# Cross-attention on eight cores: chunks 1 and 2 normalised with queries as rows, small groups scored apart, values computed in place

**Profile.** The page is one execution under the profiler, slowest core; times in us unless marked ns, Lnnn a source line. Parts: engine busy times, 40 slices in busy tenths (PEclk is TensorE's granted clock), DMA queues, the critical chain, the costliest instruction groups (busy, mean ns, idle before and its releaser), DMA issues.

```text
span 52.3 us, 1424 instructions; the slowest of 8 cores (51.1 to 52.4 us)
## 1 busy us (share of the span) xinstructions
PE 44.5 (85%) x618; PEld 32.6 (62%) x618; DVE 26.5 (51%) x54; ACT 15.6 (30%) x29; POOL 9.1 (17%) x22
## 2 busy tenths in 40 slices
PE   2998999539999999999989879879999869999800
PEld 2997546337999547677845238668878637747300
DVE  2930014808350992349589104824279895890420
ACT  0180004095600008000910424799680020212100
POOL 5900013009680000000000000050508400000000
PEclk9999999999999999999999999999999999999997
DMA  0499999999999999996522003257650000000032
GB/s 0 85 270 171 216 283 322 317 300 345 279 302 353 338 337 317 372 327 194 161 100 64 0 8 25 47 87 241 58 64 0 0 0 13 0 6 0 0 142 109
DMA packets 3322, 8.17 MB, mean 156 GB/s; under 512 B 514, under 2 KB 1445, under 8 KB 3317
## 3 DMA queue, kind: packets, MB, share of 16 engines
q1 hardware_dynamic: 3093, 7.92, 52.6%
q10 hardware_dynamic: 224, 0.18, 1.6%
HBM read 7.52 MB, written 0.33 MB: 150 GB/s over the span
## 4 chain that ended last, share of the span: by engine, by line
PE 57%; DMA 17%; DVE 7%; ACT 5%; issue 4%; SPq 3%
DMA wk<-in_wk 17%; PE ps_t L291 6%; PE ps_t L300 5%; PE ps_p L271 5%; PE ps_p L311 5%; PE ps_o L402 4%; PE ps_p L318 4%; PE ps_t L433 3%; DVE pT L645 2%; DVE q_pad L631 2%; PE ps_p L393 2%; PE ps_t L402 2%; PE ps_s L342 2%; PE ps_s L412 2%; PE ps_s L335 2%
## 5 line engine op out<-in xcount | busy, mean ns | idle before, releaser
L739 POOL COPY v_pad<-v_all 120x128 f32<-120x128 f32 (+1 forms) x6 | 1.4, 274 | 20.7 <-DMA v_all<-v_b 20.7
L291 PE MATMUL ps_t<-cc,wkh 128*128 128x154 f32 x24 | 3.6, 302 | 1.2 <-ACT wkh L556 1.1
L439 PE MATMUL ps_s<-zeros 128*128 128x128 bf16 x38 | 3.6, 283 | 1.0 <-DVE zeros L659 1.0
L291 PEld LDWEIGHTS ps_t<-cc,wkh 128*128 128x128 f32 x24 | 3.2, 190 | 1.6 <-issue 1.3
L251 PE MATMUL ps_o<-xq 128*128 128x320 f32 (+1 forms) x12 | 4.0, 457 | 0.2
L439 PEld LDWEIGHTS ps_s<-zeros 128*128 128x128 bf16 x38 | 3.5, 132 | 1.0 <-DVE zeros L659 1.0
L733 POOL COPY wkh<-wk 128x256 f32<-128x256 f32 x4 | 3.3, 849 | 3.9 <-DMA wk<-in_wk 3.9
L657 DVE COPY wkh<-wk 128x256 f32<-128x256 f32 x4 | 2.3, 622 | 2.5 <-DMA wk<-in_wk 2.5
L631 DVE TENSOR_REDUCE q_pad<-ps_s 128x8 f32<-128x616 f32 (+1 forms) x4 | 2.4, 655 | 2.1 <-PE ps_o L335 1.3
L612 DVE SCALAR_TENSOR_TENSOR kx<-ps_t,half_of,spread_of 128x240 f32<-128x240 f32 x6 | 2.3, 460 | 1.9 <-PE ps_t L300 1.9
L251 PEld LDWEIGHTS ps_o<-xq 128*128 128x128 f32 (+1 forms) x12 | 2.0, 188 | 1.8 <-DMA xq<-in_xq 0.9
(11 more groups left out here) (109 smaller groups left out, 94.9 us busy)
## 6 DMA issues: line engine op xcount, KB each, us to landing
wks<-in_wks SPq DMA_DIRECT2D x2, 640.0 KB, 12.5
wv<-in_wv SPq DMA_DIRECT2D x2, 640.0 KB, 14.5
wvs<-in_wvs SPq DMA_DIRECT2D x2, 640.0 KB, 17.5
wk<-in_wk SPq DMA_DIRECT2D x2, 384.0 KB, 9.6
xq<-in_xq SPq DMA_DIRECT2D x2, 288.0 KB, 5.1
cc<-in_cc SPq DMA_DIRECT2D x1, 512.0 KB, 8.0
wk<-in_wk SPq DMA_DIRECT2D x2, 256.0 KB, 9.0
wo<-in_wo SPq DMA_DIRECT2D x2, 160.0 KB
```

Of the source, the lines that this page charges most:

```text
L291: nc.tensor.matmul(key_columns(c, 0, N_TXT), k_weights(0, k, c), cT[:, k, 0:B * N_TXT].rearrange("p (b t) -> p b t", b=B), start=(k == 0), ...
L439: nc.tensor.matmul(ps_s[:, 0, 0:128], zeros[:, :], zeros[:, :], start=True, stop=True)
```

**Old kernel.**

- device time, median of 3: 54.93 us (54.08 to 55.65)
- profiled execution, span of the slowest core: 52.4 us
- TensorE busy: 44.5 us (85%)
- VectorE busy: 26.5 us (51%)
- ScalarE busy: 15.6 us (30%)
- GpSimd busy: 9.1 us (17%)
- granted TensorE clock, mean by core: 0.992 to 1.000

**Computes.**

```python
q = heads(x @ to_q_w)                       # x 16 x 128 x 320, 20 heads of 16
# context 16 x 128 x 512, tokens: 77 text, 4 object, 4 others, 43 image
for g in (text, object, others, image):     # each with its own key and value weights
    p = softmax(q @ heads(ctx[g] @ k_w[g]).T / 4)   # a softmax of its own
    out += merge(p @ heads(ctx[g] @ v_w[g]))
return out @ to_out_w + to_out_b + x
```

**Change tried.** Text and image keys of chunks 0 and 1 come first and chunk 2's later. Chunk 0 keeps the old course (transposed maxima, sums, inverses, division). For chunk 1, VectorE, GpSimd and ScalarE compute maxima, subtraction, exponentials, sums and the logarithm of the sums on the scores that have queries as rows; maximum and logarithm together go into the queries' padding, so that the exponentials of the turned scores come out normalised. Chunk 2 isn't scored a second time: its probabilities are finished with queries as rows and transposed. Object and other tokens are scored for all heads in one block of six products. Batch 1's keys are permuted so that the second value tile comes out with its rows where `v_pad` wants them; no values pass through a DMA. The weights of the small groups' values load ahead of the large ones'. Constants are made on the core. All tiles of PSUM become slices of one. Chunk 1's and 2's heads and outputs come first, and chunk 0's last. The core of it, with the lines that went left out:

```diff
+UNITS = ((0, 0), (0, 1), (1, 0), (1, 1), (2, 0))
 SLOTS = STRIPS * STRIP
 EB = 2 * B
 Q_B = STRIPS * STRIP
 Q_E = B * Q_B + HD
+GROUPS = ((0, N_TXT), (N_TXT, N_IP))
+N_FIRST = 128 - N_TXT
+N_A = 128
+N_LEFT = B * N_TXT - N_A
+PLACES = (((0, N_TXT), (N_TXT, N_IP), (N_BIG, N_OBJ), (N_BIG + N_OBJ, N_OTH)),
+          ((N_LEFT, N_TXT - N_LEFT), (N_LEFT + N_SML, N_IP), (N_LEFT, N_OBJ), (N_LEFT + N_OBJ, N_OTH)))
+BLOCK = N_SML * HP * B
+N_SETS = NC * 2
...
+            def small_scores():
+                for c in range(NC):
+                    for b in range(B):
+                        keys = k_small[:, c * B + b, :, :] if c < 2 else k_small2[:, b, :, :]
+                        to = view(small_at[:, c * BLOCK + b:], (B * HP, N_SML), (B, HP))
+                        mm = nc.tensor.matmul(to, qu[c][:, b, :], keys, start=True, stop=True)
+                mm.then_inc(s_small, 1)
...
+            def scores(*units):
+                for e in range(2):
+                    if units[0] < 4:
+                        pe.wait_ge(k_out[UNITS[units[0]][0]], e + 1)
+                    for b in range(B):
+                        i = e * B + b
+                        for j in range(2):
+                            for n in units:
+                                c, rows = UNITS[n][0], strip_of(n, j)
+                                keys = kn[rows, b, :] if c == 2 else kx[rows, e, c, b, 0:N_BIG]
+                                mm = nc.tensor.matmul(scores_at(n)[:, j, i * S:i * S + N_BIG], qs[c][rows, i, :], keys,
+                                                      start=True, stop=True)
+                                if i == EB - 1 and j == 1:
+                                    mm.then_inc(s_done[n], 1)
+            def turned_scores_of(c):
                 for e in range(2):
                     for b in range(B):
+                        i = e * B + b
                         for j in range(2):
+                            for n in (2 * c, 2 * c + 1):
+                                rows = strip_of(n, j)
+                                keys = kp[rows, e, c, :] if b else kx[rows, e, c, 0, :]
+                                mm = nc.tensor.matmul(turned_scores(n)[:, j, i * S:(i + 1) * S], keys,
+                                                      qt[c][rows, i, :], start=True, stop=True)
+                mm.then_inc(t_done[c], 1)
...
+            def turn_last():
+                for j in range(2):
+                    for i in range(EB):
+                        mm = nc.tensor.transpose(last_turned[:, j, i * S:(i + 1) * S], p_3[:, j * EB + i, :], ident[:, :])
+                mm.then_inc(turned_2, 1)
...
+            for part in range(2):
+                for c in range(2):
+                    pe.wait_ge(wk_set[c], 1 + part)
+                    text_keys(c, (2 * part, 2 * part + 1))
+            for part in range(2):
+                for c in range(2):
+                    pe.wait_ge(wk_set[c], 3 + part)
+                    image_keys(c, (2 * part, 2 * part + 1))
+            turn_queries(1)
+            pe.wait_ge(qs_out[0], 1)
+            pe.wait_ge(ind_out, 1)
+            scores(0, 1)
+            turn_queries(2)
+            pe.wait_ge(wk_set[2], 1)
+            pe.wait_ge(qs_out[1], 1)
+            text_keys(2, range(KC))
+            pe.wait_ge(k_out[0], 2)
+            pe.wait_ge(s_max[0], 1)
+            scores(2, 3)
+            pe.wait_ge(wk_set[2], 2)
+            image_keys(2, range(KC))
+            pe.wait_ge(qs_out[2], 1)
             pe.wait_ge(c_small, 2)
             for g in range(2):
                 pe.wait_ge(w_ks[g], 16)
+                mm = small_part(g, wks, ks_at)
             mm.then_inc(ks_done, 1)
+            pe.wait_ge(k_out[2], 1)
+            for g in range(2):
+                pe.wait_ge(w_vs[g], 16)
+                mm = small_part(g, wvs, vs_at)
+            mm.then_inc(vs_done, 1)
             pe.wait_ge(ks_out, 1)
+            pe.wait_ge(selk_set, 1)
+            pe.wait_ge(s_max[1], 1)
             small_keys()
+            pe.wait_ge(s_out[0], 1)
+            scores(4)
+            pe.wait_ge(k_small_out, 2)
+            pe.wait_ge(qu_set, 3)
+            small_scores()
+            pe.wait_ge(vs_out, 1)
             pe.wait_ge(w_v[0], 16)
+            values_a(range(KC // 2))
+            pe.wait_ge(s_out[1], 1)
+            pe.wait_ge(row_small, 1)
+            turn_maxima(0)
+            values_a(range(KC // 2, KC))
+            pe.wait_ge(m_out[0], 1)
+            pe.wait_ge(sub_small, 1)
+            pe.wait_ge(small_keys_set, 4)
+            pe.wait_ge(kp_set, 1)
+            turned_scores_of(0)
+            pe.wait_ge(cv_set, 3)
             pe.wait_ge(w_v[1], 16)
             values_b(range(KC))
+            pe.wait_ge(sel_set, 2)
+            small_sums()
+            pe.wait_ge(p_exp[0], 2)
+            pe.wait_ge(sub_2, 2)
+            pe.wait_ge(sums_set, 2)
+            sum_groups()
+            pe.wait_ge(z_row, 2)
+            turn_maxima(1)
+            pe.wait_ge(z_inv, 1)
+            spread_inverses()
+            pe.wait_ge(m_out[1], 1)
             pe.wait_ge(va_out, 2)
+            pe.wait_ge(vb_out, 2)
+            turned_scores_of(1)
+            pe.wait_ge(norm_2, 5)
             pe.wait_ge(p_norm, 1)
+            turn_last()
+            pe.wait_ge(p_exp[1], 2)
+            for b in range(B):
+                heads_of(1, b)
+            pe.wait_ge(p_exp[2], 1)
             heads_of_last()
             pe.wait_ge(w_o, 64)
+            for b in range(B):
+                pe.wait_ge(ot_out[1], 1 + b)
+                output(1, b)
+            pe.wait_ge(ot_out[2], 1)
             output_of_last()
             pe.wait_ge(p_norm, 2)
             for b in range(B):
                 heads_of(0, b)
             for b in range(B):
+                pe.wait_ge(ot_out[0], 1 + b)
                 output(0, b)
...
+            def scores_out(n):
+                act.wait_ge(s_done[n], 1)
+                nc.scalar.activation(s_1[:, n - 2, :, :], score_blocks(n),
+                                     ACT.Copy).then_inc(s_out[n - 2], 1)
+            def first_exponentials(n):
+                act.wait_ge(s_sub[n - 2], 2)
+                flat = s_1[:, n - 2, :, :].rearrange("p i k -> p (i k)")
+                nc.scalar.activation(flat, flat, ACT.Exp, scale=SCALE).then_inc(s_exp[n - 2], 1)
...
+            def values_out(at, b, rows, done):
+                for to, of in in_slots(v_pad[rows, b, :, :], at[rows, :]):
+                    copied = nc.scalar.activation(to, of, ACT.Copy)
+                copied.then_inc(done, 1)
...
+            first_exponentials(2)
+            first_exponentials(3)
+            act.wait_ge(sub_small, 1)
+            nc.scalar.activation(p_small[:, :], p_small[:, :], ACT.Exp, scale=SCALE).then_inc(exp_small, 1)
+            maxima_out(0)
+            act.wait_ge(cleared, 1)
             act.wait_ge(va_done, 1)
+            values_out(va_at, 1, slice(64, 128), va_out)
+            for n in range(2):
+                exponentials(n)
+            act.wait_ge(sub_2, 2)
+            nc.scalar.activation(p_2[:, :, :].rearrange("p i k -> p (i k)"), p_2[:, :, :].rearrange("p i k -> p (i k)"),
+                                 ACT.Exp, scale=SCALE).then_inc(exp_2, 1)
+            for n in range(2):
+                act.wait_ge(s_sum[n], 2)
+            act.wait_ge(sum_small, 1)
+            nc.scalar.activation(view(z_g[:, 0, 1, 0, :], (NC * 2 * HP * B, 2), (1, 2 * HP * B)),
+                                 view(z_g[:, 0, 1, 0, :], (NC * 2 * HP * B, 2), (1, 2 * HP * B)), ACT.Ln).then_inc(z_log, 1)
             act.wait_ge(vb_done, 1)
+            act.wait_ge(va_out, 1)
+            values_out(vb_at, 1, slice(0, N_TXT), vb_out)
+            values_out(vb_at, 0, slice(64, 128), vb_out)
             maxima_out(1)
+            act.wait_ge(vb_out, 2)
+            values_out(va_at, 0, slice(0, N_TXT), va_out)
             exponentials(2)
             exponentials(3)
+            act.wait_ge(turned_2, 1)
+            nc.scalar.activation(pT[:, 4, :, :, :].rearrange("p j n q -> p j (n q)"), last_turned, ACT.Copy).then_inc(p_exp[2], 1)
...
+            maxima_in_queries(0)
+            maxima_in_queries(1)
+            maxima_of_copy(2)
+            maxima_of_copy(3)
+            dve.wait_ge(k_small_done, 1)
+            nc.vector.tensor_tensor(k_small[:, :, :, :], view(ks_turned, (N_SML, 2 * B), (1, N_SML), (0, HP)),
+                                    view(id_block[:, :], (0, 2 * B), (0, N_SML), (1, HP)), ALU.mult).then_inc(k_small_out, 1)
+            nc.vector.tensor_tensor(k_small2[:, :, :, :],
+                                    view(ks_turned[0:XC[2], 2 * B * N_SML:], (N_SML, B), (1, N_SML), (0, HP)),
+                                    view(id_block[0:XC[2], :], (0, B), (0, N_SML), (1, HP)), ALU.mult).then_inc(k_small_out, 1)
+            dve.wait_ge(s_done[4], 1)
+            maxima_of(4, [score_blocks(4, g) for g in range(2)])
```

(172 more changed lines are left out.)

534 lines of the change are left out of this document (186 added, 348 removed).

**Effect.** The edit cost 2.2% of the run time.

The changed kernel took 55.5 us (median of 4 runs, 54.87 to 56.74) against 54.53 us (54.08 to 55.65, a fourth run beside the three of the 54.93 us). The ratio of 1.0216, 95% interval 1.0131 to 1.0301, is taken over the fast runs alone, those within 1.5% of a kernel's fastest and with neither die behind the other. The kernel is slower, clear of the noise, where 53.1 us had been forecast; whether by more or less than 2% these runs leave open. The profiled execution took 56.74 us and was slower on one of its cores than the other three, so it serves here to show where the time goes; the other three have the same pattern in a weaker form (slowest cores of 52.9 to 53.7 us at mean clocks of 0.929 to 0.935). In the runs listed by core in this study, the device time was mostly 1.8 to 2.0 us above the span of the slowest core.

What follows compares the result with a forecast made beforehand. TensorE was taken to bound the kernel between the keys and the last division. Of 2.9 us less net work the chain gives back about 1.1, so 54.93 - 1.8 = 53.1 us, range 51.4 to 55.2.

Steps and rivals of the forecast that it cites:

- TensorE sets the end between the keys and the last division: From 17.3 to 44.8 us TensorE is busy 24.9 of 27.5 us; net 2.9 us of its work go.
- Six small score products: Work added on TensorE, put at 0.7 us from transposes and keys of like size.
- The eight transposes of probabilities: Work added on TensorE, put at about 1.2 us from transposes and keys of like size.
- GpSimd's subtraction: In chunk 1's chain after the maxima: 960 columns, about 2.6 us a unit, from 25 until 28 us.
- The chain through four engines: From chunk 1's scores near 20 us to chunk 0's heads at 45.4 us, against 47.17 us before.
- the 1.8 us that were forecast: Gain over the whole kernel: 2.9 us less TensorE work, of which the chain gives back about 1.1 us.
- The strongest way to the other side: VectorE and ScalarE delay each other, some twenty handoffs late by 0.2 us; 57 us. Slower by over 2%: 0.13.
- The head of the kernel: The part up to the keys at 11.7 us, said to wait for weights that the change leaves in place.

**Why the prediction was wrong.**

The prediction added up work and durations at full clock and took the clock as given. That step failed, and it was the main cause: in the changed kernel TensorE's granted clock drops from 2.4 to 1.2 GHz, on most cores from 24 to 27 us on, behind products of 16 to 120 columns and short waits, and on some from 37 us on, behind waits of 0.7 and 1.0 us for VectorE. On the core that set the time it was a wait of 1.37 us for the small groups' value weights and those thin products behind it; two cores of that execution fell at 27 us with no wait for weights, after 0.3 us for VectorE. In the four timed executions the slowest core had a mean clock of 0.907 to 0.935 and a span of 52.9 to 54.9 us, while the cores that kept 0.99 and over had 48.8 to 49.5 us; the kernel before kept 0.99 and over on all cores in its profiled execution, with 51.1 to 52.4 us. With 42 unused products of zeros put into the waits and among the thin products, all eight cores kept the clock and the time was 53.4 us; with 12 of them ahead of the weights' wait alone it was 53.85 us. In one of its four executions all eight cores kept 0.994 and over, and that one took 52.29 us, against 53.86 us for the kernel before with all cores at full clock on the same chip. So the rest of the change does bring time, and the clock takes it away.

The size of the loss can be read from two cores of one execution. A mean clock of 0.907 over 54.9 us means that the core spent 10.2 us at half clock. From the second half of the small value weights' products to the turned scores of chunk 0 it needed 11.8 us, and the core at full clock 7.0 us: 4.8 us more. The Trainium skill, in "TensorE: Matmul & The Clock Gate", section Terms, puts the penalty at the throttled time times the share of clock that is missing. By that page an estimate for this core is 5.1 us, half of the 10.2; the trace, with 4.8 us, agrees.

Point by point:

- **"TensorE sets the end between the keys and the last division, and some 2.9 us of its work go."** Right: from 11.7 us on TensorE was busy 31.9 us on a full-clock core, where it had been 34.6 to 35.4 us. The gain is there on a core whose clock holds: spans of 49.2 us in the median, against 51.8 us (median of 53) for such cores of the kernel before on one of the two chips. That is 2.6 us less.
- **Six small score products for 0.7 us.** Mis-sized: they took 1.62 us at full clock. Each loads weights of 128 columns for 64 columns of product, and that loading fills 1.55 of the 1.69 us that the timeline gives them; the sum had taken them from transposes and keys. The eight transposes of probabilities, put at 1.2 us, took 1.07 us.
- **GpSimd's subtraction for 2.6 us a unit.** It took 2.0 us.
- **The chain through four engines ends with chunk 0's heads at 45.4 us.** They began at 44.32 us on the full-clock core, 2.85 us ahead of the kernel before. The chain was good for more than the 1.8 us that were forecast: this part of the gain was put too small. On the slowest core the half clock moved the same heads to 49.88 us.
- **The strongest way to the other side: VectorE and ScalarE hold each other up, heads near 49 us and 57 us of time.** The heads of the slowest core came near it, by luck; the mechanism was another. On the full-clock core none of it happens; on the slow one it is TensorE that is late.
- **The head of the kernel waits for weights that the change leaves in place.** True to 11.7 us only. The DMA engines are busy to nearly 1.0 until 26 us, and the change moved a need for 1.3 MB of small value weights from 28 us to 21 us, into that stretch. Nothing was allowed for this wait. By itself it cost 0.2 to 1.4 us of TensorE's time on the four cores where it showed; the lower clock cost the slowest of them more. With the same loads swapped in the kernel before and nothing else, its value products waited 3.1 to 4.2 us, all eight cores fell to half clock, and the time was 62.55 us, where the kernel before had 53.86 to 58.59 us on that chip.

The section "HAM oscillation — how this bites in real kernels" of the same page of the Trainium skill tells of a kernel whose waits for DMA throttle the array again before each burst of work. The swapped loads show one such wait here: the clock of one core fell at 23.3 us, in a wait of 3.1 us for weights, and the value products behind it ran at half clock. The changed kernel shows a milder form: waits of 0.3 to 1.4 us, not all of them for DMA, next to thin products, were enough on some cores and not on others.

What stays open: which core falls, and for how long. A core with a wait of 0.2 us for the weights fell for 6.8 us, one with 0.7 us did not fall there. With chunk 2's scores moved ahead of the wait, the wait for the DMA went, one of 0.7 us for VectorE came, and two of eight cores still fell; the time was 55.22 us, no better than the 54.83 and 55.5 us of the changed kernel. With zeros among the thin products alone seven of eight held there, but the time was 56.59 us, and in each execution the slowest core had a mean clock of 0.903 to 0.936. That the clock costs the time is shown; that waits and thin products both have a part is what filling them suggests, and their shares aren't settled.

**What to carry to other kernels.**

Where a change takes work from a TensorE that is nearly always busy, ask what it does to the clock: list the waits and the products with few columns that now stand together, since the slowest of eight cores sets the time. Read spans beside each core's granted clock before explaining a time; one core at full clock shows what the new order is worth. And check that weights which are wanted earlier can have landed by then while the DMA engines are still full.

**What the runs showed of the hardware that was not expected.**

- Unused work made the kernel faster: 12 products of zeros of about 64 ns each (0.77 us) gave 53.85 us, where the same kernel without them took 54.83 and 55.5 us on two other chips.
- The clock fell on a TensorE that the profile shows busy for 7.3 of 8.7 us, and on core 0 for all of the time from 24 us to the fall at 27 us: here a high busy share did not mean that the clock would hold.
- The eight cores run the same program, and in one execution their mean clocks lay between 0.907 and 0.993, with spans 5.5 us apart.
